# A two-layer kernel in which routing ranks, low weight parts, layer weights and the last tile are arranged in another way

## The chip, the cores and the metric

One core of one Trainium2 chip runs the program. The metric is the device time of one execution in microseconds (us). A core has TensorE (PE: matmuls and transposes; PEld is its weight load), VectorE (DVE), ScalarE (ACT), GpSimd (POOL) and SyncE (SP, which here only issues DMAs). They run side by side and wait for each other on semaphores.

## What is computed

The input x has 2048 rows of 1024 numbers.

```python
# layer 0: quantise x in 8 buckets, gate, two experts out of 8
logits = einsum('bsh,he->bse', q, gate_w)            # q = quantised x
topv, topi = top_k(logits, 2); w = softmax(topv)
x = x + einsum('bsh,eho,bse->bso', q, expert_w, w_e) # w_e: w at the two experts
# layer 1: a linear layer with an adapter per batch row, then a masked linear layer
base = einsum('bsi,oi->bso', x, weight) + bias  (+ scale * low-rank adapter)
dots = softmax(base @ centroids.T / 0.1); hits = dots > 0.01
out = where(any(hits, 1)[:, None] & any(hits, 0)[assignments][None, :],
            base @ weight2.T + bias2, 0)
x = x + out
```

## The kernel before

The rows are 16 tiles of 128 (`NT`). Every engine has its program in one block, written out by hand, and runs it in order. The order of work is set by these programs and by semaphores; no scheduler or pool is involved. Products in full precision use the three-term split: an operand is kept as a rounded high part and a low part (the rest), and high*high, high*low and low*high are summed, so each 128x1024 step of a product is six matmuls of 512 columns.

**Stage 1, quantising** (to about 316 us). DVE and ACT quantise x pair by pair and write it to DRAM (`q_dram`); TensorE folds the two weights of layer 1 into one product, which GpSimd stores as `m_dram` (eight chunks `[128, 1088]`), and computes the gate logits.

**Stage 2, routing** (to about 340 us). `choose` finds the two best experts of each row (`hotC` holds both as ones, tiles 0 to 13 first, then tiles 14 and 15). Two matmuls give the rank inside a tile (`tri`) and the count of each tile and expert (`ones`). DVE sums counts over tiles and experts with `scan`, splits each row's slot number into a 128-row tile `shi` and a row `slo`, and writes the one-hot tables `hotB` (rows), `hotA` and `hotX` (tiles). 32 matmuls with `hotB` and `hotX` give `toku`, the list of rows that go into each slot, and GpSimd gathers them from `q_dram` (`tin`). Tables for the other engines (`mt_need`, `freeat`, `fills`, `slotu`, semaphore `tables`) are written by DVE ahead of `toku`.

**Stage 3, experts** (to about 780 us). Tiles of 128 slots, sorted by expert, up to `MT` = 39; here 36 are run (the row of `yout<-main` in the profile counts 36). Two slots of SBUF hold one expert each, with a high and a low half of eight chunks (`wslots`; even experts in slot 0, odd ones in slot 1). A tile is 48 matmuls, and the next tile's eight transposes (`turn_rows`) stand ahead of them. `exp_lo` counts chunks whose low part is written; TensorE waits for it in quarters (`PARTS`), and `tile_done` counts the quarters that TensorE has finished, after which DVE may overwrite (`freeat`). The high chunks of experts 0 and 1 are written by ACT, their low chunks by DVE in `lower` (from `raw0` and `raw1`), with `lower_first(s)`, the low part of the first two tiles' rows, between them. From expert 2 on DVE copies (`CAST wslots<-stage`) and subtracts (`TENSOR_TENSOR wslots<-stage,wslots`). GpSimd subtracts the low part of every later tile's rows (`rest`, split<-gring) and issues the gathers (`gather`, a one-column copy to `idx` and an indirect DMA).

**Stage 4, layer 1** (to the end). SP loads `m_dram` into the space of slot 0's low half once all tiles of expert 6 are done; ACT copies the high part (`wslots<-wslots`), DVE subtracts the low part (`merged`, semaphore `m_lo`). GpSimd waits for all of `y_dram` (the expert results, stored by ACT) and gathers the two rows of every token (`gring`, `tin`); DVE adds them to x (`total`); TensorE transposes (`turn_x1`, pst<-ident,gring), ACT writes the high part (`high`), DVE the low part (`low`), and pairs of tiles go through `product1`, the adapter's matmuls, `lora`, and the DVE steps `scale`, `judge`, `result` and `add`. After the last pair TensorE and DVE find whether all columns are selected (`clu`, `cselb`, `flag`), and SP reads `flag` at the end.

In the order of each program before: DVE runs `lower` for chunks 0 to 3 of expert 0, `lower_first(0)`, chunks 4 to 7, chunks 0 and 1 of expert 1, `lower_first(1)`, chunks 2 to 7; in stage 4 it runs `total(0, 0, 0)`, the last two `merged`, `total(0, 1, 1)`, `low(0, 0)`, `low(1, 1)`.

Of the kernel before, what the change touches and what calls it, by code (L numbers as in the profile page):

```python
# [28 lines left out]
F32 = mybir.dt.float32  # L29
# [11 lines left out]
P = 128  # L41
# [4 lines left out]
E = 8  # L46
TOPK = 2
G = 8
LEVELS = 64
SCALAR_MASK = (2, 4, 6)  # L50
PRODUCTS = (1, 2, 3, 5, 6, 8, 9)
# [44 lines left out]
def build(nc, x, thresholds, deltas, zero_points, adapter, gate_w, expert_w, w1, b1, lora_a, lora_b,  # L96
# [9 lines left out]
    with ExitStack() as ctx:  # L106
# [14 lines left out]
        with ExitStack() as under:  # L121
# [3 lines left out]
        (gw, par, par2, sc, rcol, logit, b1c, adpf, rowi, tri, tok, mt_row) = view(  # L125
            2 * WE, ("gw", [P, KC, E], F32), ("par", [P, 4, G], F32), ("par2", [P, 4, G], F32), ("sc", [P, 8, E], F32),
            ("rcol", [P, 8, NT], F32), ("logit", [P, NT, E], F32), ("b1c", [P, KC], F32), ("adpf", [P, E], F32),
            ("rowi", [P, P], BF16), ("tri", [P, P], BF16), ("tok", [P, 2, NT], F16), ("mt_row", [P, MT], BF16))
# [22 lines left out]
        with ExitStack() as under:  # L151
            rbuf, mt_cmp, slots, sli, sli2, slo, shi, mt_exp, mt_int, tint = (
                under.enter_context(nc.sbuf_tensor(name, shape, dt)) for name, shape, dt in (
                    ("rbuf", [P, 10, NT, E], F32), ("mt_cmp", [P, MT, E - 1], F32), ("slots", [P, 2, NT], F32),
                    ("sli", [P, 2, NT], I32), ("sli2", [P, 2, 2, NT], I32), ("slo", [P, 2, NT], F16),
                    ("shi", [P, 2, NT], F16), ("mt_exp", [P, MT], F32), ("mt_int", [P, MT], I32),
                    ("tint", [P, E], I32)))
# [13 lines left out]
        freeat = sb("freeat", [P, PARTS, E], I32)  # L171
        fills = sb("fills", [P, 1], I32)
# [71 lines left out]
        m_store = sem("m_store")  # L244
        x_first = sem("x_first")
# [17 lines left out]
        slots_ready = sem("slots_ready")  # L263
# [18 lines left out]
        exp_lo = sem("exp_lo")  # L282
        tin_in = [sem(f"tin_in{i}") for i in range(2)]
# [9 lines left out]
        m_in = [sem(f"m_in{i}") for i in range(2)]  # L293
# [60 lines left out]
        def _(sp):  # L354
# [101 lines left out]
            need = sp.value_load(fills[0:1, 0:1], min_val=1, max_val=PARTS * MT + 1)  # L456
            sp.wait_ge(tile_done, need)
            sp.wait_ge(m_store, 16 * KC)

            for k in range(KC):  # L460
                if k >= 2:
                    sp.wait_ge(m_in[k % 2], 16 * (k // 2))
                sp.dma_start(w2part(wf, 1)[:, k, :], m_dram[:, k, :]).then_inc(m_in[k % 2], 16)
# [9 lines left out]
            for b in range(2):  # L473
                store(NT - 2 + b, b)
            for b in range(2):
                sp.wait_ge(out_store[b], 16 * NT // 2)
# [25 lines left out]
        def _(pool):  # L502
# [11 lines left out]
            nc.gpsimd.iota(sc[:, 5, :], [[1, A]], base=0, channel_multiplier=0, **kw).then_inc(iota_done, 1)  # L514
            nc.gpsimd.iota(rowB[:, :, :], [[1, P], [0, 2 * NT]], base=0, channel_multiplier=0,
# [74 lines left out]
            for s in range(2):  # L590
                turn(s, s, True, True)
# [29 lines left out]
        def _(act):  # L621
# [200 lines left out]
            def high(t, b):  # L822
# [3 lines left out]
                nc.scalar.copy(split[:, b, 0, :, :], pst[:, :, :]).then_inc(x1_hi, 1)  # L826
# [24 lines left out]
            for k in range(KC):  # L851
                act.wait_ge(m_in[k % 2], 16 * (k // 2 + 1))
# [9 lines left out]
            with act.Fori(0, NT // 2 - 1) as i:  # L862
                pair(i, True)
# [3 lines left out]
        def _(dve):  # L867
# [8 lines left out]
            V.memset(ones[:, :], 1.0)  # L876
            V.tensor_scalar(tri[:, :], rowi[:, :], parti[:, :], None, ALU.is_gt)
# [126 lines left out]
            choose(0, NT - PAIR)  # L1004
# [5 lines left out]
            def scan(a, b, c, n, at):  # L1010

                shift = 1
                while shift < n:
                    V.tensor_copy(at(b, 0, shift), at(a, 0, shift))
                    chain(V.tensor_tensor(at(b, shift, n), at(a, shift, n), at(a, 0, n - shift), ALU.add))
                    a, b, c, shift = b, c, b, 2 * shift
                return a

            dve.wait_ge(counted, 1)
            chain(V.tensor_copy(rbuf[:, 5, :, :], psg[:, 0:P].rearrange("p (t e) -> p t e", e=E)))  # L1020
# [537 lines left out]
```

## Time and profile before

| | us |
|---|---|
| median of 3 runs | 1042.86 (1042.43 to 1043.58) |
| the profiled execution, its own time | 1041.62 |
| its span, first to last instruction | 1039.8 |
| outside the span (1041.62 - 1039.8) | 1.8 |
| TensorE busy | 897.7 (86% of the span) |
| VectorE, ScalarE, GpSimd busy | 587.8, 473.8, 211.9 |
| share of the chain that ended last: TensorE, VectorE, ScalarE | 64%, 8%, 3% |

The chain of work that ended last is followed back from the last instruction to what released it. A time on an engine counts for the result only where that chain passes through it; idle time elsewhere costs nothing. Starts in the rows are counted from the start of the span. A row with a count (x6) merges instructions that follow each other; a bracket at its end gives the idle time ahead of it and what ended it.

### The profile page before, as it was taken

What the parts mean: (1) busy time and instruction counts of PE and PEld (TensorE: products, weight loads), DVE (VectorE), ACT (ScalarE), POOL (GpSimd) and SP (SyncE); (2) the same over time, 40 slices, a digit from 0 to 9 for tenths busy, and PEclk for the clock granted to TensorE, in tenths of its full rate; (3) what the DMA queues carried; (4) which work ended last, traced back from release to release, by engine and by line L of the source; (5) the groups of instructions that cost most, each with busy time, mean ns of one, the idle gap of its engine ahead of it and who ended that gap; (6) DMA issues with size and microseconds to landing.
All of it is one profiled execution on the core that took longest, in us unless ns stands there. A gap on an engine that the chain in (4) does not pass through costs nothing.

```text
span 1039.8 us, 13186 instructions
## 1 busy us (share of the span) xinstructions
PE 897.7 (86%) x4141; PEld 690.7 (66%) x4142; DVE 587.8 (57%) x580; ACT 473.8 (46%) x430; POOL 211.9 (20%) x196
## 2 busy tenths in 40 slices
PE   2687499499454798999999999999992999999997
PEld 2454355355343586888888888888881888887785
DVE  7999999999998898490000007000006454455553
ACT  6998999999986121222222222232215112212220
POOL 3000100100000233353222333223202221122200
PEclk8688789699676699999999999999995999999999
DMA  8413524222238278583222224422247244444410
GB/s 235 144 47 146 189 85 154 92 92 104 69 135 332 94 277 305 194 323 134 101 81 101 81 81 161 149 101 81 81 135 254 86 149 149 169 169 169 154 65 40
DMA packets 50504, 148.43 MB, mean 143 GB/s; under 512 B 15600, under 2 KB 15600, under 8 KB 50288
## 3 DMA queue, kind: packets, MB, share of 16 engines
q1 hardware_dynamic: 32480, 82.73, 23.1%
q0 software_dynamic: 12384, 45.98, 12.7%
q10 hardware_dynamic: 5616, 19.41, 4.6%
q8 instruction: 14, 0.23, 0.1%
q14 instruction: 10, 0.08, 0.0%
HBM read 106.32 MB, written 45.45 MB: 146 GB/s over the span
## 4 chain that ended last, share of the span: by engine, by line
PE 64%; DVE 8%; ACT 3%; issue 3%; DMA 1%; DVEq 1%; POOL 0%; POOLq 0%; ACTq 0%
PE main L1261 55%; PE pst L1410 3%; PE psg L1261 3%; DVE wslots L1117 2%; PE pst L1464 1%; DVE qrow L955 1%; DVE wslots L1082 1%; ACT buckets L711 1%; PE psl L1261 1%; DVE buckets L933 1%; ACT buckets L716 1%; DVEq L1112 1%; DMA tin<-q_dram,toku 1%; DMA tin<-y_dram,slotu 1%; DMA y_dram<-yout 0%
## 5 line engine op out<-in xcount | busy, mean ns | idle before, releaser
L1261 PE MATMUL main<-wslots,split 128*128 (+1 forms) x2496 | 589.7, 394 | 4.1 <-DVE wslots L1082 4.0
L1261 PEld LDWEIGHTS main<-wslots,split 128*128 128x128 f32 x2496 | 466.3, 189 | 103.8 <-issue 8.3
L787 ACT COPY yout<-main 128x1024 f32<-128x1024 f32 x36 | 36.5, 1013 | 300.2 <-PE main L1261 300.2
L1261 PE MATMUL main<-raw,stage 128*128 128x512 f32 x288 | 136.8, 632 | 12.1 <-DVE qrow L955 10.6
L1117 DVE CAST wslots<-stage 128x1024 fp32r<-128x1024 f32 x48 | 42.0, 876 | 177.5 <-PE main L1261 175.1
L573 POOL TENSOR_TENSOR split<-gring,split 128x1024 fp32r<-128x1024 f32 x34 | 83.5, 2457 | 253.2 <-ACT gring L781 253.2
L1261 PEld LDWEIGHTS main<-raw,stage 128*128 128x128 f32 x288 | 57.8, 207 | 79.6 <-issue 66.9
L955 DVE COPY_PREDICATED qrow<-mask,buckets 128x2048 f32<-128x2048 uint8 x36 | 90.5, 2515 | 0.4
L1128 DVE TENSOR_TENSOR wslots<-wslots 128x1088 fp32r<-128x1088 f32 x8 | 9.9, 1296 | 133.6 <-ACT wslots L853 133.6
L711 ACT ACTIVATE buckets<-xa,par 128x2048 int32<-128x2048 f32 x40 | 80.6, 2014 | 0.0
L716 ACT ACTIVATE buckets<-buckets,par 128x2048 f32<-128x2048 int32 x40 | 80.0, 2008 | 0.0
L1082 DVE TENSOR_TENSOR wslots<-stage,wslots 128x1024 fp32r<-128x1024 f32 x48 | 69.2, 1442 | 1.7
L1355 PE MATMUL pst<-ident,qrow 128*128 128x128 f32 x120 | 20.5, 327 | 52.8 <-DVE qrow L953 43.3
L933 DVE TENSOR_SCALAR buckets<-buckets,par 128x2048 f32<-128x2048 f32 x40 | 55.4, 1385 | 0.0
L1355 PEld LDWEIGHTS pst<-ident,qrow 128*128 128x128 f32 x120 | 17.1, 174 | 54.3 <-DVE qrow L953 43.6
L830 ACT CAST lowr<-stage 48x256 fp32r<-48x256 f32 x8 | 3.2, 403 | 108.6 <-DVE stage L1162 108.6
L780 ACT CAST split<-pst 128x1024 fp32r<-128x1024 f32 x34 | 34.5, 1016 | 27.3 <-ACT yout L787 23.9
L559 POOL DMA_INDIRECT tin<-q_dram,idx x34 | 38.3, 1125 | 28.2 <-POOL idx L556 26.7
L527 POOL DMA_DIRECT2D stage<-in_L_cond_weight x8 | 15.4, 1929 | 140.2 <-PE psg L1261 124.7
L1410 PE MATMUL pst<-ident,tin 128*128 128x128 f32 x280 | 37.2, 277 | 6.5 <-DMA tin<-q_dram,toku 6.5
L1410 PEld LDWEIGHTS pst<-ident,tin 128*128 128x128 f32 x280 | 33.3, 143 | 11.2 <-DMA tin<-q_dram,toku 6.7
L928 DVE TENSOR_SCALAR mask<-mag,par 128x2048 uint8<-128x2048 f32 x28 | 36.6, 1309 | 0.0
(211 smaller groups left out, 928.8 us busy)
## 6 DMA issues: line engine op xcount, KB each, us to landing
stage<-in_L_ffn_expert_w SPq DMA_DIRECT2D x48, 512.0 KB, 5.2
y_dram<-yout ACTq DMA_DIRECT2D x36, 512.0 KB, 2.6
q_dram<-qrow SPq DMA_DIRECT2D x8, 1024.0 KB, 5.3
raw<-in_L_ffn_expert_w SPq DMA_DIRECT2D x16, 512.0 KB, 5.5
stage<-in_x SPq DMA_DIRECT2D x16, 512.0 KB, 5.1
out<-yout SPq DMA_DIRECT2D x16, 512.0 KB, 2.7
xa<-in_x SPq DMA_DIRECT2D x7, 1024.0 KB, 4.9
m_dram<-mev POOLq DMA_DIRECT2D x8, 544.0 KB, 3.0
```

Of the source, the lines that this page charges most:

```text
L559: nc.gpsimd.indirect_dma_start(out=to[:, b, :], out_offset=None, in_=source, in_offset=bass.IndirectOffsetOnAxis(ap=idx[:, n, b:b + 1], ax ...
L573: nc.gpsimd.tensor_tensor(split[:, b, 1, :, :], gring[:, b, :].rearrange("p (k i) -> p k i", k=KC), splitf[:, b, 0, :, :], ALU.subtract).t ...
L711: nc.scalar.activation(wide(bucket[g]).bitcast(I32), wide(xa[:, p % 2, :, :]), ACT.Copy, scale=by(par2[:, 1, :], g)).then_inc(steps_ready, 1)
L716: nc.scalar.activation(wide(bucket[g]), wide(bucket[g]).bitcast(I32), ACT.Copy, scale=by(par[:, 1, :], g)).then_inc(scaled, 1)
L928: V.tensor_scalar(wide(mask[:, g % 4, :, :]), wide(magnitude[p % 2]), by(par2[:, 0, :], g), None, ALU.is_gt)
L933: V.tensor_scalar(wide(bucket[g]), wide(bucket[g]), by(par2[:, 2, :], g), by(par2[:, 3, :], g), ALU.max, ALU.min).then_inc(clipped, 1)
L955: last = V.copy_predicated(row, wide(mask[:, g % 4, :, :]), wide(bucket[g]))
L1082: V.tensor_tensor(expart(wslots, odd, 1)[:, c, :], whole, expart(wf, odd, 0)[:, c, :], ALU.subtract).then_inc(exp_lo, 1)
L1117: V.tensor_copy(expart(wslots, odd, 0)[:, c, :], stage[:, c % RING, :]).then_inc(exp_hi, 1)
L1261: return nc.tensor.matmul(o, l, r, start=start, stop=stop)
L1355: last = nc.tensor.transpose(main[:, 1, k * P:(k + 1) * P] if t == NT - 1 else pst[:, k, :], qrow[:, t // 2 % 2, t % 2, k * P:(k + 1) * P] ...
L1410: last = nc.tensor.transpose(main[:, 1, k * P:(k + 1) * P] if second else pst[:, k, :], tin[:, b, k * P:(k + 1) * P], ident[:, :])
```

## The change

- Routing: the sums over tiles are made on TensorE. `rank` adds, in one accumulating group in `psg`, `tri` times `hotC` and, for each tile t, `ones` times `hotC[t]` to the columns of all later tiles and of a total; all but three of these stand ahead of the wait for tiles 14 and 15. DVE's scans, integer shifts and masks are replaced by fewer steps in floating point (rounding by adding and subtracting `ROUND`). `hotA` and `hotX` are written ahead of `hotB`, which is written in two halves, and the 32 matmuls wait for each half apart and write `psl`.
- Experts: chunks 5, 6 and 7 of expert 1's low half are written by GpSimd, between its gathers for tiles 2 and 3. DVE runs chunks 0 to 5 of expert 0 ahead of `lower_first(0)` and chunks 0 to 3 of expert 1 ahead of `lower_first(1)`, and waits for GpSimd's three before it starts expert 2. TensorE starts tile 0 before it transposes tile 1.
- Layer weights: SP loads `m_dram` as each quarter of expert 6's last tile is done (`M_PART`), up to four in flight (two before).
- Layer start: the first tile's product needs only its own low part and the chunks of the weights that are there; tile 1's transposes stand in the middle of it, in `main`; DVE runs `low(0, 0)` ahead of `total(0, 1, 1)`.
- Last tile: the row choice and its flag are made while the last product runs, and the last tile's result is finished, added and stored in two halves of 512 columns.

```diff
+M_PART = (0, 1, 1, 2, 2, 3, 3, 3)
+POOL_LOW = 5
...
@@ sync
+            for k, part in enumerate(M_PART):
+                if k == 0 or part > M_PART[k - 1]:
+                    need = sp.value_load(freeat[0:1, part, E:E + 1], min_val=1, max_val=PARTS * MT + 2)
+                    sp.wait_ge(tile_done, need)
+                if k >= 4:
+                    sp.wait_ge(m_in[k % 4], 16)
+                sp.dma_start(w2part(wf, 1)[:, k, :], m_dram[:, k, :]).then_inc(m_in[k % 4], 16)
@@ gpsimd
-            for s in range(2):
-                turn(s, s, True, True)
+            turn(0, 0, True, True)
+            for c in range(POOL_LOW, KC):
+                pool.wait_ge(zero_hi, KC + c + 1)
+                nc.gpsimd.tensor_tensor(expart(wslots, 1, 1)[:, c, :], raw1[:, c, :], expart(wf, 1, 0)[:, c, :],
+                                        ALU.subtract).then_inc(pool_lo, 1)
+            turn(1, 1, True, True)
@@ vector, routing
-            s = scan(5, 6, 7, NT, lambda buf, lo, hi: rbuf[:, buf, lo:hi, :])
...
-            s = scan(0, 1, 2, E, lambda buf, lo, hi: sc[:, buf, lo:hi])
+            chain(V.tensor_scalar(sc[:, 1, :], psg[:, P:P + E], P / 2 - 0.5, 1.0 / P, ALU.add, ALU.mult))
+            chain(V.tensor_scalar(sc[:, 0, :], sc[:, 1, :], ROUND, ROUND, ALU.add, ALU.subtract))
+            chain(V.tensor_tensor(part[:, :, :], sc[:, 0:1, :].broadcast_to((P, E, E)), upto[:, :, :], ALU.mult))
+            chain(V.tensor_reduce(ends, part[:, :, :], axis=AX.X, op=ALU.add))
...
+            for n in range(2):
+                V.tensor_tensor(hotB[:, :, n * NT:(n + 1) * NT], rowB[:, :, 0:NT],
+                                slo[:, n:n + 1, :].broadcast_to((P, P, NT)), ALU.is_equal
+                                ).then_inc(slots_half, 1)
@@ vector, experts
                 lower(0, c, raw0[:, c, :])
-                if c == KC // 2 - 1:
+                if c == 5:
                     lower_first(0)
-            for c in range(KC):
+            for c in range(POOL_LOW):
                 dve.wait_ge(zero_hi, KC + c + 1)
                 lower(1, c, raw1[:, c, :])
-                if c == 1:
+                if c == 3:
                     lower_first(1)
+            dve.wait_ge(exp_lo, KC + POOL_LOW)
+            dve.wait_ge(pool_lo, KC - POOL_LOW)
+            dve.sem_inc(exp_lo, KC - POOL_LOW)
@@ vector, layer 1
+            low(0, 0)
             total(0, 1, 1)
-            low(0, 0)
             low(1, 1)
@@ vector, last tile
+                for h in range(2):
+                    at = slice(h * NB, (h + 1) * NB)
+                    dve.wait_ge(last_half, h + 1)
+                    V.tensor_tensor(yout[:, 1, at], main[:, 1, at], biasx[:, at], ALU.add).then_inc(half_out, 1)
+                    dve.wait_ge(half_out, h + 1)
+                    V.scalar_tensor_tensor(yout[:, 1, at], yout[:, 1, at], qsel[:, t:t + 1], tile_of(x1, t)[:, at],
+                                           ALU.mult, ALU.add).then_inc(half_ready, 1)
@@ tensor, routing
+            early = NT - PAIR
...
+            rank(0, ones, hotZ[:, :, :], True)
+            rank(0, tri, hotC[:, 0:early, :], False)
+            for t in range(early):
+                earlier(t, t + 1)
+            pe.wait_ge(hots_ready, 1)
+            rank(early, tri, hotC[:, early:NT, :], False)
+            for t in range(early, NT):
+                last = earlier(t, t + 1)
@@ tensor, layer 1
+                if isinstance(i, int) and i == 0:
+                    product1(0, 0, 0, KC // 2)
+                    turn_x1(1, 1)
+                    product1(0, 0, KC // 2)
```

Three places in the order of the programs. First, DVE in routing, from the counts on, before (`rbuf`, `tint` and `sc` are small tables of counts):

```order
L1020 COPY rbuf<-psg 128x128
L1014 COPY rbuf<-rbuf 128x8
L1015 TENSOR_TENSOR rbuf<-rbuf 128x120
L1014 COPY rbuf<-rbuf 128x16
L1015 TENSOR_TENSOR rbuf<-rbuf 128x112
L1014 COPY rbuf<-rbuf 128x32
L1015 TENSOR_TENSOR rbuf<-rbuf 128x96
L1014 COPY rbuf<-rbuf 128x64
L1015 TENSOR_TENSOR rbuf<-rbuf 128x64
L1023 TENSOR_TENSOR rbuf<-rbuf 128x128
L1024 TENSOR_TENSOR rbuf<-rbuf,psl 128x128
L1027 TENSOR_SCALAR tint<-rbuf 128x8
```

The same place in the change (`part` and `upto` are 8 x 8 tables for the sum over experts):

```order
L1035 TENSOR_SCALAR sc<-psg 128x8
L1036 TENSOR_SCALAR sc<-sc 128x8
L1037 TENSOR_TENSOR part<-sc,upto 128x64
L1039 TENSOR_REDUCE sc<-part 128x8
L1040 TENSOR_TENSOR sc<-sc 128x8
L1041 SCALAR_TENSOR_TENSOR rbuf<-sc,psg 128x128
```

Twenty steps before the subtraction that gives each expert's first tile (L1032 before, L1040 now), of which those above are the first twelve, have become four.

Second, the low chunks of experts 0 and 1. DVE before (raw0 belongs to expert 0, raw1 to expert 1; split is the rows' low part):

```order
L1082 TENSOR_TENSOR wslots<-raw0,wslots 128x1024 x4
L1089 TENSOR_TENSOR split<-pst,split 128x512
L1092 TENSOR_TENSOR split<-pst,split 128x512
L1082 TENSOR_TENSOR wslots<-raw0,wslots 128x1024 x4
L1082 TENSOR_TENSOR wslots<-raw1,wslots 128x1024 x2
L1096 TENSOR_TENSOR split<-main,split 128x1024
```

DVE in the change:

```order
L1087 TENSOR_TENSOR wslots<-raw0,wslots 128x1024 x6
L1094 TENSOR_TENSOR split<-pst,split 128x512
L1097 TENSOR_TENSOR split<-pst,split 128x512
L1087 TENSOR_TENSOR wslots<-raw0,wslots 128x1024 x2
L1087 TENSOR_TENSOR wslots<-raw1,wslots 128x1024 x4
L1101 TENSOR_TENSOR split<-main,split 128x1024
L1087 TENSOR_TENSOR wslots<-raw1,wslots 128x1024
```

and GpSimd in the change, from the first gather on (before, no row stands between its four copies and gathers of `idx`):

```order
L581 DMA tin<-q_dram,toku 128x1024 x2
L592 TENSOR_LOAD used
L592 ISA x2
L571 COPY idx<-toku 128x1
L574 DMA tin<-q_dram,idx 128x1024
L608 TENSOR_TENSOR wslots<-raw1,wslots 128x1024 x3
L571 COPY idx<-toku 128x1
L574 DMA tin<-q_dram,idx 128x1024
```

Three chunks have left DVE's program and stand in GpSimd's; two more chunks of expert 0 stand ahead of the rows' low part.

Third, TensorE where layer 1 begins, before:

```order
L1464 MATMUL pst<-ident,gring 128x128 x16
L1524 UNCONDITIONAL_BRANCH
L1524 ISA
L1261 MATMUL main<-wslots,split 128x512 x48
L1493 REGISTER_ALU
```

and in the change:

```order
L1510 MATMUL pst<-ident,gring 128x128 x8
L1289 MATMUL main<-wslots,split 128x512 x24
L1510 MATMUL main<-ident,gring 128x128 x8
L1289 MATMUL main<-wslots,split 128x512 x24
L1289 MATMUL psg<-split,heads_w 112x256 x24
```

The second tile's eight transposes have moved from ahead of the first product into its middle.

## Rows read from the trace of the kernel before

**Rows 1.** Timeline of routing: start us, us, engine, line, operation [idle before].

```profile
325.91 0.29 DVE L1020 COPY rbuf<-psg 128x128 f32<-128x128 f32 x1 [0.47 <-PE psg L1261]
...
329.81 0.17 DVE L1032 TENSOR_TENSOR sc<-sc 128x8 f32<-128x8 f32 x1
...
331.25 0.18 DVE L1038 CAST sli<-slots 128x32 int32<-128x32 f32 x1
...
332.19 2.29 DVE L1047 TENSOR_TENSOR hotB<-rowB,slo 128x4096 f16<-128x4096 f16 x1
334.40 0.80 DVE L1049 TENSOR_TENSOR hotA<-tileB,shi 128x1248 f16<-128x1248 f16 x1
...
335.97 0.44 DVE L1054 TENSOR_TENSOR mt_cmp<-mt_row,sc 128x273 f32<-128x273 bf16 x1
...
336.10 2.80 PE L1261 MATMUL psg<-hotX,hotB 128*128 128x39 f16 x32 [10.23 <-DVE hotX L1051]
...
338.94 0.20 DVE L1069 CAST toku<-psg 128x39 uint32<-128x39 f32 x1 [0.26 <-PE psg L1261]
```

**Rows 2.** Timeline of the first expert tiles, same columns.

```profile
339.95 4.62 DVE L1082 TENSOR_TENSOR wslots<-raw,wslots 128x1024 fp32r<-128x1024 f32 x4
...
347.24 0.69 DVE L1089 TENSOR_TENSOR split<-pst,split 128x512 fp32r<-128x512 f32 x1 [2.66 <-ACT split L770]
...
348.64 6.89 DVE L1082 TENSOR_TENSOR wslots<-raw,wslots 128x1024 fp32r<-128x1024 f32 x6
349.98 13.08 PE L1261 MATMUL main<-wslots,split 128*128 x48
...
396.66 3.01 PE L1261 MATMUL main<-wslots,split 128*128 x12 [3.25 <-DVE wslots L1082]
...
400.38 3.01 PE L1261 MATMUL main<-wslots,split 128*128 x12 [0.71 <-DVE wslots L1082]
```

**Rows 3.** Timeline of DVE and GpSimd where both read SBUF.

```profile
454.55 2.73 POOL L573 TENSOR_TENSOR split<-gring,split 128x1024 fp32r<-128x1024 f32 x1 [5.57 <-ACT gring L781]
455.06 3.31 DVE L1082 TENSOR_TENSOR wslots<-stage,wslots 128x1024 fp32r<-128x1024 f32 x1
...
459.00 1.23 DVE L1082 TENSOR_TENSOR wslots<-stage,wslots 128x1024 fp32r<-128x1024 f32 x1
```

**Rows 4.** Timeline of the passage from experts to layer 1.

```profile
768.92 16.21 SPq L463 DMA_DIRECT2D wslots<-m_dram  x8
...
784.12 7.39 DVE L1128 TENSOR_TENSOR wslots<-wslots 128x1088 fp32r<-128x1088 f32 x6 [133.61 <-ACT wslots L853]
...
794.38 1.28 DVE L1151 SCALAR_TENSOR_TENSOR gring<-tin,wts,gring 128x1024 f32<-128x1024 f32 x1 [0.97 <-DMA tin<-y_dram,slotu]
...
797.72 1.01 ACT L826 CAST split<-pst 128x1024 fp32r<-128x1024 f32 x1 [0.98 <-PE pst L1464]
...
800.64 1.22 DVE L1156 TENSOR_TENSOR split<-pst,split 128x1024 fp32r<-128x1024 f32 x1
...
801.91 1.97 PE L1464 MATMUL pst<-ident,gring 128*128 128x128 f32 x8 [4.23 <-DVE split L1156]
```

**Rows 5.** The chain that ended last, same stretch: start, us, what.

```profile
781.15 4.90 DMA y_dram<-yout
```

**Rows 6.** The page's DMA issues: count, KB each, median us to landing.

```profile
y_dram<-yout ACTq DMA_DIRECT2D x36, 512.0 KB, 2.6
...
out<-yout SPq DMA_DIRECT2D x16, 512.0 KB, 2.7
```

**Rows 7.** Timeline of the end.

```profile
1034.75 1.28 DVE L1178 SCALAR_TENSOR_TENSOR yout<-yout,qsel,x 128x1024 f32<-128x1024 f32 x1
...
1038.51 0.15 DVE L1241 CAST flag<-smx 128x1 int32<-128x1 f32 x1
```

**Rows 8.** One-microsecond stretches at tile 0: engines' busy time, TensorE's granted clock, DMA.

```profile
353.00:354.00 1.00, 1.00 (x4) 0.71 (x4) 1.00 (x2) 0.00 (x0) 0.00 (x0) 0.50 0.47 57
354.00:355.00 1.00, 1.00 (x6) 0.83 (x5) 1.00 (x2) 0.00 (x0) 0.00 (x0) 0.97 0.74 254
```

More of the change, by code:

```diff
@@ L292, in build @@
         m_lo = sem("m_lo")
-        m_in = [sem(f"m_in{i}") for i in range(2)]
+        m_in = [sem(f"m_in{i}") for i in range(4)]
         xc_in = [sem(f"xc_in{i}") for i in range(2)]
@@ L472, in _ @@
                 store(2 * i + 1, 1)
[L473 to L476, printed above, removed]
+            store(NT - 2, 0)
+            for h in range(2):
+                sp.wait_ge(half_ready, h + 1)
+                sp.dma_start(out[rows(NT - 1), h * NB:(h + 1) * NB], yout[:, 1, h * NB:(h + 1) * NB]
+                             ).then_inc(half_store, 16)
+            sp.wait_ge(out_store[0], 16 * NT // 2)
+            sp.wait_ge(out_store[1], 16 * (NT // 2 - 1))
+            sp.wait_ge(half_store, 32)
             sp.wait_ge(flag_ready, 1)
@@ L825, in high @@
                 act.wait_ge(x1_T, t + 1)
-                nc.scalar.copy(split[:, b, 0, :, :], pst[:, :, :]).then_inc(x1_hi, 1)
+                second = isinstance(t, int) and t == 1
+                nc.scalar.copy(split[:, b, 0, :, :], spread(main[:, 1, :]) if second else pst[:, :, :]).then_inc(x1_hi, 1)
             def pair(i, more):
@@ L861, in _ @@
             high(1, 1)
-            with act.Fori(0, NT // 2 - 1) as i:
+            pair(0, True)
+            with act.Fori(1, NT // 2 - 1) as i:
                 pair(i, True)
@@ L1211, in whole @@
                 add(2 * i, 0)
-                result(i, 2 * i + 1, 1)
-                add(2 * i + 1, 1)
                 if more:
+                    result(i, 2 * i + 1, 1)
+                    add(2 * i + 1, 1)
                     low(2 * i + 3, 1)
+                else:
+                    row_choice()
+                    row_flag()
+                    last_result()
             V.memset(cacc[:, :], 0.0)
@@ L1437, in multiply @@
                     for k in range(KC):
+                        if begin and k == KC // 4:
+                            turn_rows(1, 1, 1)
                         if begin and k == KC // 2:
@@ L1448, in multiply @@
                             last.then_inc(tile_done, 1)
-            for b in range(2):
-                turn_rows(1, b, b)
+            turn_rows(1, 0, 0)
             for b in range(2):
@@ L1462, in turn_x1 @@
                 pe.wait_ge(x1_ready, t + 3)
+                second = isinstance(t, int) and t == 1
                 for k in range(KC):
-                    last = nc.tensor.transpose(pst[:, k, :], gring[:, b, k * P:(k + 1) * P], ident[:, :])
+                    last = nc.tensor.transpose(main[:, 1, k * P:(k + 1) * P] if second else pst[:, k, :],
+                                               gring[:, b, k * P:(k + 1) * P], ident[:, :])
                 last.then_inc(x1_T, 1)
@@ L1475, in product1 @@
                 for k in range(first, end):
+                    if isinstance(t, int) and t == 0:
+                        pe.wait_ge(m_lo, k + 1)
                     for sp_, mp in ((0, 0), (0, 1), (1, 0)):
```

149 lines of the change are left out of this document (77 added, 72 removed).

## The prediction

> **What bounds the kernel now.** I read the page first, then the chain that ended last, then the timeline of each stretch in which that chain leaves TensorE. From the fourth expert tile to the last one, and through seven pairs of layer 1, TensorE follows on itself and the chain stays on it; nothing in the change shortens those stretches. It leaves TensorE in four places, and the change touches all four.
>
> In routing it runs on VectorE: small steps one behind the other, from the copy of the counts at 325.91 to the table `hotB` at 332.19; then the two tile tables; then TensorE's 32 small matmuls from 336.10, and `toku` at 338.94, which waited only 0.26 [rows 1]. The gathers hang on `toku`.
>
> In the first expert tiles VectorE writes low chunks while TensorE works them off. Tile 0 starts at 349.98, but the place where it counts is tile 3, the first of expert 3: TensorE stands 3.25 and 0.71 there until VectorE's chunks are written, and goes on at 400.38 [rows 2]. So a microsecond that VectorE gains between 340 and 400 is a microsecond of the result, up to about those 4.0 and what moves tile 0.
>
> Between experts and layer 1 the chain is the store of the last expert tile, 4.90 us on its way [rows 5], the gathers, `total` at 794.38, a transpose, a copy, the low part at 800.64 and the second transpose at 801.91 [rows 4].
>
> At the end it is `add` on VectorE at 1034.75 and then, side by side, the last store (2.7 us to landing [rows 6]) and the flag, at 1038.51 [rows 7].
>
> **Part 1, routing.** The twenty steps from 325.91 to 329.81 took 3.90 us [rows 1]. Four take their place: two of 8 columns and two of 64. The five steps behind the sum over experts took 0.94, so a short step costs about 0.2; for 64 columns I take 0.26, between that and the 0.29 of the 128-column copy. That is 2 x 0.2 + 2 x 0.26 = 0.92, a gain of 2.98. The five steps 331.25 to 332.19 become three: 3 x 0.2 = 0.6, a gain of 0.34. `hotB`, 2.21 us start to start, becomes two halves of 1.1 each and moves behind `hotA` and `hotX` (1.57), so the sum of the tables on VectorE stays. VectorE then comes to `mt_cmp` 3.3 us earlier. TensorE's 32 matmuls took 2.80, so 1.4 for each half: the first half is done under the second half of `hotB`, and the rest ends 1.6 us behind it, while `mt_cmp` and the small tables behind it take 338.94 - 0.26 - 335.97 = 2.7. So the tables, not the matmuls, are what `toku` waits for, and the wait of 0.26 goes too. One step (`fills`) is gone. Together 3.3 + 0.26 + 0.06 = 3.6; 0.1 goes back for one matmul more behind `hots_ready`. The ranks of the first 14 tiles lie under VectorE's choice for tiles 14 and 15 and cost nothing; without that cover they would cost about 16 x 2.80 / 32 = 1.4. **Gain 3.5.** Bounds: the halves of `hotB` are rows of 16 numbers now; if each took as long as the whole did, 2.2 is lost, so 1.3 to 3.6.
>
> **Part 2, the first tiles.** Shift everything by those 3.5. VectorE sat idle for 2.66 ahead of the rows' low part at 347.24 [rows 2]; chunks 4 and 5 of expert 0 (6.89 / 6 = 1.15 each) fit in. Three chunks leave for GpSimd. That is 5 x 1.15 = 5.75 saved. Against it stands what GpSimd does meanwhile. A GpSimd subtraction of 128x1024 ran from 454.55 in 2.73 us; the VectorE subtraction issued at 455.06, both operands in SBUF like the chunks here, took 3.31 instead of 1.23 [rows 3]. It stood still for 2.08, the time of the other's work. GpSimd's three start when its gather for tile 2 is issued, in the middle of VectorE's chunks, so each is paid: 3 x 2.08 = 6.24, if they take turns or if GpSimd comes last, since VectorE waits for all three anyway. Net, VectorE comes to expert 2 later by 6.24 - 5.75 = 0.5, with the extra wait 0.6. The gather for tile 3 is queued behind GpSimd's chunks, some 10 us later than now, and its rows are wanted only when tile 2 starts, over 10 us after that.
>
> The Trainium skill speaks against this part of the change: in "SBUF — State Buffer", section "Who interferes with whom", a VectorE instruction with two SBUF inputs and a GpSimd instruction that reads SBUF exclude each other for their whole length. "GPSIMD Engine Reference", section 3.1, gives about 2.6 cycles an element; with 1.2 GHz from its section 1 that is an estimate of 2.2 us a chunk, 6.7 for three against 6.2 by the row. The trace agrees within a tenth of a microsecond per chunk.
>
> Tile 0 may start some 1.5 to 2 us earlier on TensorE, since tile 1's transposes no longer stand ahead of it, but they are inserted behind its second chunk, and TensorE has slack until tile 3: nothing. TensorE goes on in tile 3 at 400.38 - 3.5 + 0.6 = 397.5. **Parts 1 and 2: gain 2.9**, and from there to the last expert tile TensorE follows on itself, so this stays.
>
> **Part 3, entry to layer 1.** The eight loads of `m_dram` were issued from 768.92 over 16.21 us [rows 4], and the last expert tile's store, issued among them at 781.15, took 4.90 [rows 5] where the median is 2.6 [rows 6]. By quarters they begin 8 us earlier and are over before it: 2.3 us less. That is not passed on whole. VectorE's six `merged` end at 784.12 + 7.39 = 791.5, then two steps of 1.28 with waits: 794.3 in place of 795.66 (794.38 + 1.28), 1.4 gained. From there: transposes 2.0 (as at 801.91), the copy 1.01, the low part 1.22 and three semaphores: TensorE starts the first product at about 798.6 on this scale; the last two `merged` (2 x 7.39 / 6 = 2.5) lie under transposes and copy. Before, continuous work began at 801.91. The work from there is the same, transposes inside. **Gain 3.3.** If the store gained nothing, 795.66 + 4.3 = 800.0, a gain of 1.9; if the gathers also gained half a microsecond nothing more comes, since VectorE bounds: 1.9 to 3.6. Tile 1's low part is then the next to be late; it has the first product's second half as cover, 24 matmuls, about 6 us (12 took 3.01 [rows 2]).
>
> **Part 4, the end.** The flag leaves the tail. TensorE gets the row choice between its matmuls (some 0.5). VectorE does the flag's reduction (over 1.2) just as the first half comes out, then four half steps of about 0.69 (as the 512-column step at 347.24 [rows 2]), 2.9 us with waits: it ends where it did, near 1036.03. The last transfer is half as long, some 0.65 less. **Gain 0.6**, from 0 to 1.2.
>
> **Sum.** 2.9 + 3.3 + 0.6 = 6.8. Against the profiled execution, 1041.62 (span 1039.8 and 1.8 around it): 1034.8. The median of the runs lies 1.24 above that execution, so 1042.86 - 6.8 = **1036.1**.
>
> **Rivals.** (a) GpSimd's chunks do not hold VectorE up. For it: nothing I found in the rows; against it, rows 3. Then VectorE comes to tile 3's chunks 5.75 earlier and TensorE's waits of 4.0 go, with perhaps 0.5 from tile 0's start; TensorE is the bound: 3.5 + 4.0 + 0.5 = 8.0 instead of 2.9, total 11.9, **1031.0**. (b) The store and the gathers stay as slow as they are, since something other than the eight loads slows them: 1.4 less, **1037.5**. (c) The halves of `hotB` run at half the rate: 2.2 less, **1038.3**. (d) Slower than before: TensorE's clock. It was granted 0.50 (the 1.2 GHz level) at 353 and 0.97 (2.4 GHz) at 354, after 4 us of matmuls without a gap from 349.98 [rows 2, 8]. The change breaks up TensorE's work at both restarts and leaves the stalls of tile 3. Each microsecond at the lower level loses half a microsecond of work, so staying low for 13.6 us more in total takes the 6.8 back; at 20 us, both restarts prolonged by 10, it is 3.2 slower, **1046**. Against it: the runs of matmuls behind each restart are as dense as before.
>
> **How the numbers follow.** Forecast 0.63, (a) 0.15, (b) 0.12, (c) 0.06, (d) 0.04. The forecast's own range, from the bounds of parts that will not all fall together, is 1034.5 to 1038.5; with (a), (b) and (c) it becomes 1030.8 to 1039.2. A measurement of this kernel tells 0.2% (2.1 us) from nothing. Faster by more: all of the forecast, (a), (b), (c) less a tail, 0.91; within 0.2%, where several lower bounds meet, 0.06; slower 0.03.
>
> **What would show it.** Part 1: `toku` at about 335.4. Part 2: VectorE's chunk subtractions of 3.3 us or GpSimd's chunks of over 3 us beside them, VectorE's first `CAST` from `stage` near 360.5, and TensorE still waiting in tile 3; if those subtractions stay at 1.2, (a) holds. Part 3: the last expert tile's store landing in 2.6, the first product's start 3.3 us closer to the last expert matmul. Part 4: no VectorE step behind the last `add`, and the end within 3.2 us of it. The prediction is wrong if tile 3 no longer waits, if the tables grow, or if the granted clock stays at 0.50 beyond 10 us behind a restart.

## The result, and the profile after

The changed kernel takes **1038.52 us** (median of five runs, 1037.9 to 1040.79) where the kernel before takes 1042.86: a ratio of 0.9965, with an interval of 0.9951 to 0.9978. By the ratio that is 3.7 us faster (the two medians lie 4.3 apart), and 6.8 were forecast. A second series gave 1038.95 beside 1042.56, and a ratio of 0.9964 (0.995 to 0.9978).

To find where time went, I cut each trace at five marks, all of them starts of rows: VectorE's first step behind TensorE's rank matmuls; `toku`; tile 0's transposes; ScalarE's copy of the last expert tile (`yout<-main`); and VectorE's first result of layer 1 (`yout<-main,biasx`). Means over traces, with their spread; the three of the third column are the changed kernel, e1_again (the same kernel) and e2_late_stage (one group of loads held back, see below):

| stretch, us | before (4 traces) | changed (3) | forecast for it |
|---|---|---|---|
| start to first step behind the ranks | 326.1 (325.9 to 326.3) | 326.1; with this routing in 16 traces 326.9 (325.8 to 328.4) | as before |
| from there to `toku` | 13.1 | 9.4 | 3.5 less, both rows together |
| `toku` to tile 0's transposes | 6.5 (6.46 to 6.61) | 6.5 to 9.4, in 16 traces 7.2 | as before |
| to the last expert tile's copy | 434.9 (434.4 to 435.7) | 437.4 (437.3 to 437.5) | 0.6 more |
| to layer 1's first result | 47.2 (46.4 to 47.9) | 43.5 in the 12 traces with the new passage (43.0 to 44.3) | 3.3 less |
| to the end | 212.5 (212.3 to 212.5) | 212.3 | 0.6 less |

Timeline of the changed kernel in routing and the first gather (start us, us, engine, line, operation, xcount, [idle before <- releaser]); it answers to [rows 1]:

```profile
323.03 1.09 PE L1425 MATMUL psg<-hotC,ones 128*128 128x128 bf16 x14
326.05 0.17 DVE L1035 TENSOR_SCALAR sc<-psg 128x8 f32<-128x8 f32 x1 [0.25 <-PE psg L1425]
...
330.64 2.35 DVE L1056 TENSOR_TENSOR hotB<-rowB,slo 128x2048 f16<-128x2048 f16 x2
...
335.47 0.19 DVE L1074 CAST toku<-psl 128x39 uint32<-128x39 f32 x1
...
336.57 2.00 POOL L581 DMA_INDIRECT tin<-q_dram,toku  x1 [18.18 <-DVE toku L1074]
...
344.88 1.97 PE L1454 MATMUL pst<-ident,tin 128*128 128x128 f32 x8 [10.13 <-DMA tin<-q_dram,toku]
```

`toku` stands 3.47 earlier than in [rows 1], no longer waits, and the halves of `hotB` cost 2.35 together, not twice 2.2. But tile 0's transposes start at 344.88, only 0.53 before the 345.41 of the kernel before: the gather took 8.3 us from its issue (344.88 - 336.57). The DMA engines were full. One-microsecond stretches of the changed kernel (busy time of PE, PEld, DVE, ACT, POOL, granted clock, DMA share, GB/s):

```profile
340.00:341.00 1.00, 0.00 (x0) 0.00 (x0) 1.00 (x1) 1.00 (x3) 0.80 (x1) 0.50 1.00 410
```

and of the kernel before:

```profile
340.00:341.00 1.00, 0.00 (x0) 0.00 (x0) 1.00 (x2) 0.00 (x0) 0.96 (x1) 0.50 0.00 0
```

Before, the weight loads had ended when the gather was issued at 340.04; now it is issued among them. In this execution they also ran later: SyncE issued expert 2's four loads at 332.87, before the change at 329.94 and in e1_again at 331.00, and the engines stayed full until 344.

Timeline of the changed kernel in the first tiles, beside [rows 2]:

```profile
348.12 13.44 DVE L1087 TENSOR_TENSOR wslots<-raw,wslots 128x1024 fp32r<-128x1024 f32 x6
348.89 9.31 POOL L608 TENSOR_TENSOR wslots<-raw,wslots 128x1024 fp32r<-128x1024 f32 x3
...
362.61 1.21 DVE L1087 TENSOR_TENSOR wslots<-raw,wslots 128x1024 fp32r<-128x1024 f32 x1
...
365.28 0.69 DVE L1125 CAST wslots<-stage 128x1024 fp32r<-128x1024 f32 x1 [1.46 <-issue]
...
398.88 3.01 PE L1289 MATMUL main<-wslots,split 128*128 x12 [2.90 <-DVE wslots L1087]
402.60 2.99 PE L1289 MATMUL main<-wslots,split 128*128 x12 [0.72 <-DVE wslots L1087]
```

VectorE's six chunks take 13.44 beside GpSimd's three instead of 6.89. Behind its last chunk stands 1.46 us in which no other engine was waited for. TensorE goes on in tile 3 at 402.60 where it did at 400.38: later than before, and 0.6 earlier in an execution whose gather landed in 5.5 us (399.76).

Passage to layer 1, changed kernel, beside [rows 4, 5]; first the timeline, then two pieces of the chain that ended last:

```profile
786.29 7.43 DVE L1136 TENSOR_TENSOR wslots<-wslots 128x1088 fp32r<-128x1088 f32 x6 [133.60 <-ACT wslots L873]
...
795.15 1.28 DVE L1159 SCALAR_TENSOR_TENSOR gring<-tin,wts,gring 128x1024 f32<-128x1024 f32 x1 [0.23 <-DMA tin<-y_dram,slotu]
...
799.54 1.23 DVE L1165 TENSOR_TENSOR split<-pst,split 128x1024 fp32r<-128x1024 f32 x1 [0.70 <-ACT split L846]
...
800.87 2.47 PE L1289 MATMUL main<-wslots,split 128*128 128x512 f32 x5 [2.41 <-issue]
```

```profile
783.32 3.78 DMA y_dram<-yout
```

The last expert tile's copy starts at 782.14 here and at 779.97 before, so TensorE's continuous work, which begins here with the first product at 800.87 and began before with the second tile's transposes at 801.91, comes 3.2 us sooner behind it.

The end of the changed kernel, beside [rows 7]:

```profile
1032.54 0.15 DVE L1228 CAST flag<-smx 128x1 int32<-128x1 f32 x1
1032.69 0.69 DVE L1214 TENSOR_TENSOR yout<-main,biasx 128x512 f32<-128x512 f32 x1
...
1034.19 1.72 SPq L486 DMA_DIRECT2D out<-yout  x2
1034.80 0.75 DVE L1216 SCALAR_TENSOR_TENSOR yout<-yout,qsel,x 128x512 f32<-128x512 f32 x1
```

The last `add` ends at 1035.55, which is 209.10 behind layer 1's first result (1035.55 - 826.45); before it was 208.54 (1036.03 - 827.49). From there to the span's end it is 3.15 instead of 3.77. Before, the chain that ended last ran through the flag in this stretch, to 1038.66, and not through the store.

### The profile page after: what moved, and what is told of

Its sections match the earlier page's. It is cut to its first block, busy times and chain, and to the rows that moved or that the text cites. A ratio compares the mean times of both kernels' runs of the same rounds, so it can differ in the third digit from the quotient of the medians.

```text
span 1038.7 us, 13202 instructions
## 1 busy us (share of the span) xinstructions
PE 899.5 (87%) x4158; PEld 692.0 (67%) x4159; DVE 588.0 (57%) x563; ACT 473.9 (46%) x430; POOL 220.1 (21%) x200
## 4 chain that ended last, share of the span: by engine, by line
PE 59%; DVE 2%; issue 1%; DMA 1%; DVEq 1%; POOL 0%; ACT 0%; ACTq 0%; POOLq 0%
PE main L1289 52%; PE pst L1454 3%; PE psg L1289 2%; DVE wslots L1125 1%; PE pst L1510 1%; DVEq L1120 1%; DMA tin<-y_dram,slotu 0%; DVE wslots L1087 0%; DMA y_dram<-yout 0%; PE psl L1566 0%; PE psg L1559 0%; DVE yout L1216 0%; DVE yout L1214 0%; DVE gring L1159 0%; POOL gring L629 0%
## 5 line engine op out<-in xcount | busy, mean ns | idle before, releaser
L1125 DVE CAST wslots<-stage 128x1024 fp32r<-128x1024 f32 x48 | 44.7, 931 | 180.8 <-PE main L1289 177.9
L1087 DVE TENSOR_TENSOR wslots<-stage,wslots 128x1024 fp32r<-128x1024 f32 x48 | 65.1, 1355 | 1.7
L542 POOL DMA_DIRECT2D stage<-in_L_cond_weight x8 | 12.4, 1553 | 137.9 <-PE psg L1289 122.6
```

The lines of the kernel that those rows point to most:

```text
L1087: V.tensor_tensor(expart(wslots, odd, 1)[:, c, :], whole, expart(wf, odd, 0)[:, c, :], ALU.subtract).then_inc(exp_lo, 1)
L1125: V.tensor_copy(expart(wslots, odd, 0)[:, c, :], stage[:, c % RING, :]).then_inc(exp_hi, 1)
```

## The experiments

The kernel before was timed beside each group: 1042.56, 1042.0, 1042.36, 1042.39 and 1042.19 us. Kernels of different groups are compared by their ratios to it.

**e1_again**: the changed kernel once more.

> The changed kernel as it is, once more, to see how far one profile stands for it. Theory L (loads): the gather of tile 0's rows lands some 7 to 8 us after it is issued, because the weight loads still fill the DMA engines to about 342; its ratio to the kernel before is 0.996 again, and VectorE's six chunk subtractions beside GpSimd's three take 13.4 us. Theory V (variance): the late gather of the first profile was a slow moment of the loads; here it lands about 5.3 us after issue, and TensorE goes on in tile 3 near 398.5.

1038.95 us, ratio 0.9964. The gather took 5.5 us, not 8.3; the stretch to the last expert tile was 437.31, as in the first trace (437.26).

**e2_late_stage**: the loads for expert 2 wait for the first gathers.

```
+            for b in range(2):
+                sp.wait_ge(tin_in[b], 16)
             for c in range(RING):
                 fetch(2 * KC + c, c)
```

> The changed kernel, but SyncE issues the first four loads of expert 2's weights (2 MB) only when the first two gathers have landed. Theory L: the loads ahead end some 5 us earlier, the gather lands within 5.3 to 6 us of its issue, all that follows moves up by 2 to 3 us, total 2 to 3 us less than the changed kernel. Theory V: the gather is no faster than in the unchanged order, total the same within 1 us. A rival cost: expert 2's chunks may come too late for VectorE, then its first CAST from stage waits on a DMA.

1037.67 us, ratio 0.9957 (0.9942 to 0.9971): 0.7 us less than the changed kernel by the ratios, inside its interval. In its trace the gather's stretch is 6.51, against 6.65 in e1 and 9.41 in the first trace of the changed kernel.

**e3_no_pool**: no chunks on GpSimd.

```
-POOL_LOW = 5
+POOL_LOW = 8
-            dve.wait_ge(exp_lo, KC + POOL_LOW)
-            dve.wait_ge(pool_lo, KC - POOL_LOW)
-            dve.sem_inc(exp_lo, KC - POOL_LOW)
```

> The changed kernel, but VectorE writes all eight low chunks of expert 1 and waits for nothing of GpSimd. Theory P (exclusive reads of SBUF): VectorE saves three blocks of 2.2 us and the 1.5 us ahead of its first CAST from stage, and pays 3 x 1.15 for the chunks: it comes to expert 2 about 4.5 us earlier, and as TensorE waits for VectorE in tile 3, the total is 4 to 5 us less. Theory Q (the loads alone cost the gain, GpSimd's chunks are a relief): 3 us more, since VectorE has three chunks more to write.

**1033.28 us, ratio 0.9908** (0.9894 to 0.9923): 5.8 faster by the ratios than the changed kernel beside it, where 4 to 5 were expected, and the fastest kernel here. Its timeline:

```profile
345.85 6.89 DVE L1087 TENSOR_TENSOR wslots<-raw,wslots 128x1024 fp32r<-128x1024 f32 x6
...
353.74 1.23 DVE L1101 TENSOR_TENSOR split<-main,split 128x1024 fp32r<-128x1024 f32 x1 [1.00 <-ACT split L794]
...
359.42 0.69 DVE L1122 CAST wslots<-stage 128x1024 fp32r<-128x1024 f32 x1
...
392.20 3.03 PE L1286 MATMUL main<-wslots,split 128*128 x12 [1.45 <-DVE wslots L1087]
395.93 3.02 PE L1286 MATMUL main<-wslots,split 128*128 x12 [0.69 <-DVE wslots L1087]
```

VectorE's six chunks take 6.89 again, it waits 1.00 for the second tile's rows, nothing stands ahead of its first `CAST`, and that comes 16.8 us behind tile 0's transposes (359.42 - 342.62); with GpSimd's chunks it is 20.4, before the change 18.0. The stretch to the last expert tile is 432.90.

**e4_late_no_pool**: the edits of both.

> Both edits of the two runs before: expert 2's loads behind the gathers, and no chunk on GpSimd. If both theories L and P hold: 6 to 7 us less than the changed kernel (some of it is lost where TensorE no longer waits in tile 3 and bounds this part itself). If only one holds: what that run alone gives.

1033.7 us, ratio 0.9915: holding the loads back adds nothing. So what costs in the changed kernel is the chunks on GpSimd with the wait for them, and not the loads. The next runs take these two apart.

**e5_no_pool_drain**: as e3, and a wait that needs no other engine.

```
+            dve.wait_ge(exp_lo, 2 * KC)
             with dve.Fori(1, E // 2) as pair:
```

> GpSimd has no chunks and VectorE does all eight, but ahead of the expert loop VectorE waits on the semaphore that counts its own sixteen low halves. Two theories of what the chunks on GpSimd cost in the changed kernel. Theory D (the wait is a cost of its own): VectorE's queue is empty when its last chunk ends, so the first high half of expert 2 follows after 1.46 us of nothing, as it does in the changed kernel; tile 3 waits as much longer and the time is about 1034.7 (1033.28 without the wait). Theory R (only reads of SBUF by GpSimd hold VectorE up): the wait costs under 0.3 us, 1033.4.

1036.0 us, ratio 0.994: 3.3 more than e3 by the ratios (2.4 more than e9, the same kernel as e3), and more than the 1034.7 of theory D. Timeline, then pieces of the chain that ended last (DVEq is VectorE's sequencer):

```profile
354.31 4.62 DVE L1087 TENSOR_TENSOR wslots<-raw,wslots 128x1024 fp32r<-128x1024 f32 x4
...
360.26 0.69 DVE L1122 CAST wslots<-stage 128x1024 fp32r<-128x1024 f32 x1 [1.33 <-issue]
```

```profile
359.15 0.55 DVEq L1117
...
359.74 0.21 DVEq L1117
```

Without the wait, in e9, the same two pieces stand 5 us ahead of the first `CAST` (at 360.59), under running steps:

```profile
355.12 0.56 DVEq L1117
355.71 0.21 DVEq L1117
```

So the wait empties VectorE's queue, and the loop's `value_load` (L1117) and the waits behind it stand in the open. No run has the wait without the `value_load`. Tile 3's output is ready 58.67 behind tile 0's transposes instead of 56.36: 2.3 more from 1.33. Part of the difference is one more wait, for a chunk of `stage` (0.97), and VectorE's steps meet GpSimd's `rest` at other places. I did not separate these.

**e6_one_chunk**: `POOL_LOW = 7`.

> The changed kernel with one low weight chunk on GpSimd instead of three, seven on VectorE. Theory D with the reads: a chunk on GpSimd costs VectorE 2.19 us and saves it 1.15, a net 1.04 against 3.1 for three, and the wait's 1.46 and an idle 0.6 stay: 1033.3 + 1.0 + 1.5 + 0.6 = 1036.4. Theory R alone: a third of the loss of 5.7, 1035.2. If GpSimd's chunk were a relief, it would be below 1033.3.

1036.77 us, ratio 0.9944, near the 1036.4 of theory D. Six chunks take 9.06: 2.17 for one chunk on GpSimd. The stretch to the last expert tile is 435.59, against 435.18 with the wait alone and 432.90 with neither: in these traces the hand-over (VectorE's wait ahead of expert 2) costs more than the one chunk.

**e7_part3_off**: as e3, passage to layer 1 as before the change (quarters, order and place of the transposes). **e8_quarters_off**: as e3, and only this:

```
-M_PART = (0, 1, 1, 2, 2, 3, 3, 3)
+M_PART = (3, 3, 3, 3, 3, 3, 3, 3)
-                if k >= 4:
-                    sp.wait_ge(m_in[k % 4], 16)
+                if k >= 2:
+                    sp.wait_ge(m_in[k % 2], 16 * (k // 2))
...
```

(The excerpt leaves out the semaphore numbers in the load and in ScalarE's wait for it, which change from `k % 4` to `k % 2` with it.)

> No chunks on GpSimd, and all of the passage to layer 1 as before the change: layer 1's weights loaded after the last quarter of the last but one expert is free, both tiles turned ahead of product 0. The prediction put this part at 3.3 us, which would be 1036.6. If the part is worth less than its own rows say (its gain given back by a later wait, at the next pairs of layer 1), 1034 to 1035.

> No chunks on GpSimd, and only the loads of layer 1's weights by quarters undone (one wait, two in flight); the new order of turns, totals and products stays. Where the loads delay the last store (4.90 against 2.6 us), the two gathers of tile 0 land 2.3 later, of which VectorE's six chunks cover 0.5 to 0.8: 1034.8 to 1035.1. If the quarters only moved loads about under cover, 1033.3, and part 3 is the order's alone.

1037.33 (ratio 0.995) and 1035.57 (0.9936). By the ratios of e3 and e9 (0.9908, 0.9917), part 3 is worth some 3.9, the quarters alone some 2.5. In the traces the stretch to layer 1's first result is 46.28 and 46.57, with the quarters 43.0 to 44.3. The chain in e8:

```profile
778.36 6.62 DMA y_dram<-yout
785.80 6.09 DMA gring<-y_dram,slotu
```

The store took 6.62 with all loads issued around it, and 3.78 in the changed kernel. The other traces say the same: GpSimd's first gather, which waits for the store, starts 5.3 to 7.4 us behind the store's issue in the eight traces without quarters and 3.4 to 5.2 in the twelve with them. The order without the quarters gains nothing in this trace; the times leave it up to 1.5.

**e9_no_pool_again**, the base for the next three.

> The kernel without chunks on GpSimd once more, as the base for the three kernels beside it. The ratio 0.9908 of the first time should come again within its interval (0.9894 to 0.9923): 1032 to 1034.5. In its trace the stretch from tile 0's transposes to the last expert tile's copy should be 432.9 us again, since it was 432.4 to 433.1 in four executions; the setup ahead of routing moved by 2 us between executions and may move again.

1033.42 us, ratio 0.9917; the stretch was 432.42. As expected.

**e10_tail_off**: as e9, the last tile in one piece, choice of rows and flag behind it.

> No chunks on GpSimd, and the last tile in one piece with the choice of rows behind it, as before the change. The prediction gave the halves 0.6: then this is 0.6 above the kernel beside it. The traces of eight executions say otherwise: from layer 1's first result to the end 212.31 before the change and 212.25 to 212.3 after it, so that this kernel is the same within 0.1, its stretch 212.3.

1033.42 us, ratio 0.9919 against 0.9917: no difference that can be measured. The last stretch is 212.64, so a third of a microsecond by the trace.

**e11_idle_tensor_tensor**, **e12_idle_copy**, **e18_idle_memset**: VectorE keeps all eight chunks and waits for nothing of GpSimd's. GpSimd runs one memset ahead of its gather for tile 2, and behind it three operations on its own buffer, of which nobody reads the result:

```
+            nc.gpsimd.memset(gring[:, 1, :], 0.0).then_inc(pool_lo, 1)
             turn(0, 0, True, True)
-            for c in range(POOL_LOW, KC):
...
+            for c in range(5, KC):
+                pool.wait_ge(pool_lo, c - 4)
+                nc.gpsimd.tensor_tensor(gring[:, 1, :], gring[:, 1, :], gring[:, 1, :],
+                                        ALU.subtract).then_inc(pool_lo, 1)
```

with `tensor_copy` and `memset` in place of `tensor_tensor` in the other two.

> VectorE does all eight chunks and waits for nothing of GpSimd's, but GpSimd runs three two-input operations of the same size at the same place, on a buffer that no one else uses then; their results go nowhere. Theory S (it is the sharing of SBUF that costs, whatever the buffers): VectorE's six chunks take 13.4 us again instead of 6.89, it comes to expert 2 about 5.5 later, and the time is 1038 to 1040. Theory B (the cost came from both working in the same buffers, or from the hand-over): six chunks in 6.9 us, 1033 to 1034.

> As the kernel beside it, with three copies on GpSimd (one input) in place of the two-input operations. If any read of GpSimd's holds VectorE's two-input operations up, a chunk that meets a copy takes as much longer as the copy lasts, some 3 to 6 us in all, 1036 to 1039. If only GpSimd's two-input operations hold it up, 6.9 us for the six chunks and 1033 to 1034.

> As the kernel with three idle copies on GpSimd, with three memsets of the same size (0.97 us each as in its trace) in their place: they write SBUF and read nothing. If reads hold VectorE up, its six chunks take 6.89 and the time is 1033 to 1034; if any work in SBUF does, 8.3 to 9.8, and 1034.5 to 1036.

1039.03 (0.9968), 1036.52 (0.9945) and 1033.62 (0.9917). The timelines, in this order:

```profile
345.82 11.99 DVE L1088 TENSOR_TENSOR wslots<-raw,wslots 128x1024 fp32r<-128x1024 f32 x6
346.60 7.85 POOL L609 TENSOR_TENSOR gring<-gring 128x1024 f32<-128x1024 f32 x3
```

```profile
347.78 9.42 DVE L1087 TENSOR_TENSOR wslots<-raw,wslots 128x1024 fp32r<-128x1024 f32 x6
348.54 5.30 POOL L609 COPY gring<-gring 128x1024 f32<-128x1024 f32 x3
```

```profile
347.13 6.89 DVE L1087 TENSOR_TENSOR wslots<-raw,wslots 128x1024 fp32r<-128x1024 f32 x6
347.89 2.98 POOL L609 MEMSET gring<- 128x1024 f32 x3
```

Work that nobody uses, in a buffer that nobody shares, costs VectorE 5.10, 2.53 and 0.00 us. What holds it up is that GpSimd reads SBUF. The chunks themselves cost more, 6.55 in the changed kernel against the 5.10 here; no run separates the 1.45 between them. The Trainium skill, "SBUF — State Buffer", section "Who interferes with whom", says just this: two SBUF inputs on VectorE contend with a GpSimd instruction that reads SBUF, not with one that only writes it. Reads and writes here agree.

**e13_routing_only**: everything undone but the new routing. **e17_routing_again**: the same kernel, another trace. **e14_before_again**, **e15_before_third**, **e16_before_fourth**: the kernel before.

> The kernel before with the new routing alone: ranks on TensorE, slots in fewer steps; first tiles, passage to layer 1 and end as before the change. If the 3.6 us that toku comes earlier reach the end whole, 1038.8 (ratio 0.9966), and the trace has 434.6 from tile 0's transposes to the last expert tile's copy, as before. If the first gather, which now starts nearer to the stage loads, gives part back, its stretch (toku to tile 0's transposes, 6.47 before) is 7 to 9.4 and the time 1039.5 to 1041.5. If stage loads come late for expert 2, the stretch to tile 3 is longer than 434.6 by that.

> Routing alone, another trace: the stretch of routing 9.4 again; the first step behind the gate at 326.0 or at 327.6, as the clock falls late or early; the first gather 6.5 to 9.4, longer than before by as much as the weight loads reach into it; the stretch to the last expert tile 434.6 to 434.8.

> The kernel before, unchanged, for a second trace: the same time within 0.1 per cent. If setup and the first gather are what varies, only these two stretches differ from the first trace (325.9 to the first step behind the gate, 6.47 from toku to tile 0's transposes), by up to 2 us each; the stretches 13.03 (routing), 434.56 (to the last expert tile) and 212.3 (layer 1) come again within 0.2.

> The kernel before. If the early fall of the clock meets both kernels by chance (6 of 14 traces with the new routing), it shows in one of these two traces about as likely as not: the gate's last 16 matmuls 3.5 us instead of 1.9, the first step behind the gate at 327.5 to 328.1. If it comes with the change, both traces have 325.9 to 326.3. The first gather takes 6.4 to 6.7 in any case, since the weight loads are over when it is issued.

> As the kernel beside it, of which this is another execution.

e13: 1040.9 us, ratio 0.9986 (0.9976 to 0.9997), that is 1.5 us, with an interval of 0.3 to 2.5, where the routing rows show 3.7. The kernel before took 1042.64 in e14. One execution each gave 1041.46 in e17, and 1042.18 and 1042.37 in e15 and e16. Some single stretches left what was expected of them: the first step behind the gate stood at 328.44 in e17, and the stretch to the last expert tile was 434.18 there and 435.73 in e15. The gate's last 16 matmuls in e13, and in e15:

```profile
321.00 3.55 PE L1280 MATMUL psl<-gw,qT 128*128 128x8 f32 x16 [0.35 <-ACT logit L679]
```

```profile
320.62 2.12 PE L1261 MATMUL psl<-gw,qT 128*128 128x8 f32 x16 [0.35 <-ACT logit L664]
```

The work is the same. In e13 the granted clock was 0.50 (the 1.2 GHz level) in each microsecond from 321 on; in e15 it was 1.00 until 322. These matmuls took 2.7 to 3.6 in 8 of the 16 traces with the new routing, and 1.9 to 2.1 in the four traces of the kernel before. e3 and e9 are the same kernel and had 1.92 and 3.55, so the fall moves from one execution to the next. The expectation for e15 and e16 was that a fall which both kernels meet by chance shows in one of the two about as likely as not; it showed in neither. Four traces are too few to say that it comes with the change.

## Why the prediction was wrong

It had the sign and the places right, and the size wrong: 3.1 us too much. 0.9965 of 1042.86 is 1039.2, the upper end of the wider range (1030.8 to 1039.2); the forecast's own ended at 1038.5. By its steps:

- **Part 1, gain 3.5.** At `toku` it is right (3.47). That this reaches tile 0 whole is not: there 2.2 are left on the means over traces (326.1 + 13.1 + 6.5 against 326.9 + 9.4 + 7.2), and routing alone gains 1.5. The step that failed is the one that shifts everything by 3.5. The gather is issued 3.5 earlier, into weight loads that had ended before: 0.6 on the means. With expert 2's loads held back (e2, e4) its stretch was 6.5 and 6.6, as before the change; with them in place it was 6.5 to 9.4 in 14 traces, 7.25 on the mean. The 0.8 in setup goes with the early fall of the clock.
- **Part 2, "VectorE comes to expert 2 later by 0.5, with the extra wait 0.6".** Behind tile 0's transposes the first `CAST` stood at 17.99 before and at 20.4 now: 2.4. The price of a chunk on GpSimd was right: (13.44 - 6.89) / 3 = 2.18 for the 2.08 of [rows 3]. (The prediction's other estimate of a chunk, 2.2, lies 0.12 above the row, not within a tenth.) The two chunks of expert 0 did fit into the idle time ahead of the rows' low part: 0.58 of 2.66 was left in e1. The term mis-sized is the extra wait, put at 0.1 and measured at 1.46, where it empties VectorE's queue ahead of register loads. That is 1.4 of the 1.8 missing; the chunks are 0.3. Nor did TensorE have slack until tile 3: it waits 0.89 for VectorE's chunks in tile 2. It goes on in tile 3 57.7 us behind tile 0's transposes where that was 55.0, and the stretch to the last expert tile is 2.5 longer, not 0.6. e3, e5 and e6 show both causes in that stretch: without chunks on GpSimd and without the wait 432.6, with the wait alone 435.2, with wait and one chunk 435.6, with wait and three 437.4. **Parts 1 and 2, forecast to gain 2.9, lose 0.3 on the means.**
- **Part 3, gain 3.3.** Measured 3.2 to 3.4 against the first trace of before, 3.7 on the means. The named cause is right: the store beside the loads takes longer (6.62 and 3.78 us). It landed in 3.78 in the profiled execution, not in 2.6, and VectorE's six `merged` covered that. The sum fits better than its halves: the prediction had 1.9 for the order alone and 1.4 for the quarters; e7, e8 and the kernel of e3 and e9 give some 1.5 and 2.5 by the ratios, and the traces show nothing for the order.
- **Part 4, gain 0.6.** The traces show 0.2 to 0.3, the times nothing. From the last `add` to the end it is 0.62 less, the size forecast for the transfer; but before the change the flag's chain ended last there, so the trace doesn't show that the transfer is what got shorter. "It ends where it did" failed: the last `add` ends 0.56 later behind layer 1's first result.
- **Rivals.** (a) is refuted by the 13.44 us and by e11, (b) by the stretch to layer 1, (c) by `hotB` at 2.35. (d) didn't come: behind both restarts the granted clock rose as before, to 0.97 at 353 and 0.99 at 807, where it had been 0.97 at 354 and 0.98 at 808. The clock did fall early at another place, at the gate, for about 1.6 us in some executions. None of the rivals was the hand-over wait.

Sum of the means: 2.2 - 2.5 + 3.7 + 0.2 = 3.6, where 3.7 were measured.

What stays open: whether the clock's early fall comes with the new routing, how 1.33 us of wait become 2.3 at tile 3, and how the 1.33 to 1.46 divide between the register load and the waits behind it.

## What to carry to other kernels

Work moved from VectorE to GpSimd was no relief while VectorE ran two-input operations from SBUF: a chunk cost VectorE 2.18 us of standing still and saved it 1.15. Look for such rows in the trace before moving work; here taking three chunks back and dropping the hand-over gave 5.8 us, or 4.9 by the second series. A semaphore wait on an engine's own last instruction can cost what its sequencer would have done meanwhile, here 1.33 to 1.46 us, so look at which register loads and waits stand behind it. A gain at the head of a stage is a gain at the end only if what it starts sooner, here a gather, doesn't meet the loads that used to be over.

## What the runs showed of the hardware

- Three GpSimd subtractions of 128x1024 held VectorE up by 5.10 us, three one-input copies by 2.53 (5.30 on GpSimd), three memsets by nothing.
- A wait for VectorE's own earlier instruction opened a gap of 1.33 to 1.46 us ahead of a loop whose head loads a register (0.55 and 0.21 of it).
- An indirect gather of 128 rows landed 5.4 to 5.5 us behind its issue with the DMA engines idle (345.41 - 340.04 and five more traces) and 5.4 to 8.3 when issued among the weight loads (14 traces).
- The store of the last expert tile took 4.51 to 6.62 us with eight loads issued around it (e13, e8 and six traces between them). With the loads issued ahead of it, it took 3.78 to 4.38 in the six traces whose chain shows it.
- The same 16 small matmuls took 1.92 us (e3) or 3.55 (e9, the same kernel), as the granted clock fell behind them or ahead of them.
